# First layer: projection ahead of the scores, SwiGLU and division behind the last maxima; last two sequences: products by token tiles in ring banks

## What was changed

First layer, on TensorE: in unit 3 the projection of the pass before is issued ahead of the scores. On VectorE its gating is issued ahead of the maxima of unit 3, and `normalise(n, 0)` (the division of the attention's first half) moves from the end of unit 6 to unit 7, behind that unit's maxima and behind the first SwiGLU step.

Last two sequences (passes 14 and 15): the projection of pass 15 goes to two ring banks, one for each tile of 128 tokens, and VectorE gates and adds it; the down product of pass 14 goes to a ring bank, with the transpose of pass 15's second norm inside it, and VectorE gates it later; the low part of pass 15's hidden layer is computed by VectorE; its down product goes to two ring banks by token tile, and is gated, added and stored by tile.

```diff
@@ TensorE
+            def project_last(n):
+                pe.wait_ge(o_ok.sem, o_ok.at(n, UNITS))
+                for t in range(TT):
+                    bank, full = claim(pe, "pj", n, t)
+                    for k in range(KO[1]):
+                        ins = mm(bank[:, 0:D], osb[:, o_tile(n, k), t * P:(t + 1) * P], wo[1][:, k, :], start=(k == 0), stop=(k == KO[1] - 1))
+                    ins.then_inc(full, 1)
@@ hidden_second: the bank R
-                    pe.wait_ge(dng_ok.sem, dng_ok.at(n - 1, 1))
+                    if n < LAST:
+                        pe.wait_ge(dng_ok.sem, dng_ok.at(n - 1, 1))
+                    else:
+                        pe.wait_ge(a_ok.sem, a_ok.at(n - 1, 1))
+            def down_part(bank, n, t, k, to):
+                for e, (x, w) in enumerate([(hact_high, w2_high), (hact_low, w2_high), (hact_high, w2_low)]):
+                    ins = mm(bank[:, to:to + D], x[:, k, t * P:(t + 1) * P], w[:, k, :], start=(k + e == 0), stop=(k + e == HID[1] + 1))
+                return ins
+            def down_beside(n, m):
+                pe.wait_ge(al_ok.sem, al_ok.at(n, 4))
+                bank, full = claim(pe, "dn", n)
+                for t in range(TT):
+                    for k in range(HID[1]):
+                        if (t, k) == (TT - 1, 2):
+                            turned("h2T", m, xn2, xn2_ok)
+                        ins = down_part(bank, n, t, k, t * D)
+                ins.then_inc(full, 1)
+            def down_last(n):
+                for t in range(TT):
+                    bank, full = claim(pe, "dn", n, t)
+                    for k in range(HID[1]):
+                        if t == 0 and k % 2 == 0:
+                            pe.wait_ge(al_ok.sem, al_ok.at(n, k // 2 + 1))
+                        ins = down_part(bank, n, t, k, 0)
+                    ins.then_inc(full, 1)
...
                     for m in first(n):
                         if u % 2 == 0:
                             scores_T(m, u // 2)
+                    if u == 3:
+                        for m in first(b):
+                            project_first(m)
                     for m, v in unit_at(n, u + 5):
                         for m in first(m):
                             if u % 2:
                                 scores(m, v // 2)
...
                     if u in (1, 2):
                         for m in second(b):
-                            project_second(m, u - 1)
+                            if m < LAST:
+                                project_second(m, u - 1)
+                            elif u == 1:
+                                project_last(m)
                     if u in (3, 4):
                         for m in second(d):
-                            down_second(m, u - 3)
+                            if m < LAST - 1:
+                                down_second(m, u - 3)
+                            elif u == 3 and m < LAST:
+                                down_beside(m, b)
+                            elif u == 3:
+                                down_last(m)
...
                     if u == 3:
-                        for m in first(b):
-                            project_first(m)
                         for m in coming(n):
                             turned("xnT", m, xn, xn_ok)
...
                         for m in second(b):
-                            turned("h2T", m, xn2, xn2_ok)
+                            if m < LAST:
+                                turned("h2T", m, xn2, xn2_ok)
@@ SyncE: the store of pass 15
+                        for t in range(TT):
+                            sp.wait_ge(yl_ok, t + 1)
+                            sp.dma_start(y_dst[m - NB][:, t, :], X[:, m - NB, t, :]).then_inc(stored, 16)
@@ GpSimd: add_projected, low_hidden and add_down no longer for pass 15
...
@@ VectorE
+            def add_last(n):
+                dve.wait_ge(x2_ok.sem, x2_ok.at(n, 0))
+                dve.wait_ge(g1_in.sem, g1_in.at(n, 16))
+                dve.wait_ge(xr_ok.sem, xr_ok.at(n, 1))
+                for t in range(TT):
+                    bank = filled(dve, "pj", n, t)
+                    v.tensor_tensor(pg[:, t, :], bank[:, 0:D], g1[:, 1, :], ALU.mult).then_inc(pl_ok, 1)
+                    dve.wait_ge(pl_ok, t + 1)
+                    ins = v.tensor_tensor(X[:, n % NB, t, :], X[:, n % NB, t, :], pg[:, t, :], ALU.add)
+                ins.then_inc(x2_ok.sem, 1)
+            def low_hidden_last(n, i):
+                dve.wait_ge(ah_ok.sem, ah_ok.at(n, i + 1))
+                v.tensor_tensor(hact_low[:, 2 * i:2 * i + 2, :], hact[:, 2 * i:2 * i + 2, :], hact_high[:, 2 * i:2 * i + 2, :].bitcast(F32),
+                                ALU.subtract).then_inc(al_ok.sem, 1)
+            def finish_last(n):
+                dve.wait_ge(y_ok.sem, y_ok.at(n, 0))
+                dve.wait_ge(g2_in.sem, g2_in.at(n, 16))
+                dve.wait_ge(x2b_ok.sem, x2b_ok.at(n, 1))
+                for t in range(TT):
+                    bank = filled(dve, "dn", n, t)
+                    v.tensor_tensor(dg[:, t, :], bank[:, 0:D], g2[:, 0, :], ALU.mult).then_inc(dl_ok, 1)
+                    dve.wait_ge(dl_ok, t + 1)
+                    v.tensor_tensor(X[:, n % NB, t, :], X[:, n % NB, t, :], dg[:, t, :], ALU.add).then_inc(yl_ok, 1)
...
                     if u == 3:
                         for m in second(b):
-                            gate_projected(m)
+                            if m < LAST:
+                                gate_projected(m)
+                            else:
+                                add_last(m)
                     if u == 6:
                         for m in second(b):
                             halve_tokens2(m)
+                        for m in second(d):
+                            if m == LAST - 1:
+                                gate_down(m)
...
                     if u == 5:
+                        for m in second(b):
+                            if m == LAST:
+                                norm2(m)
                         for m in second(d):
-                            gate_down(m)
+                            if m < LAST - 1:
+                                gate_down(m)
+                            elif m == LAST:
+                                finish_last(m)
                         for m in second(b):
-                            norm2(m)
+                            if m < LAST:
+                                norm2(m)
...
                     if u in (1, 2):
                         for m in second(d):
-                            high_hidden(m, 2 * u - 2)
-                            high_hidden(m, 2 * u - 1)
+                            for i in (2 * u - 2, 2 * u - 1):
+                                high_hidden(m, i)
+                                if m == LAST:
+                                    low_hidden_last(m, i)
...
+                    if u == 3:
+                        for m in first(b):
+                            gate_projected(m)
                     for m, w in unit_at(n, u + 5):
                         for m in first(m):
                             if u % 2:
                                 maxima(m, w)
                                 maxima(m, w + 1)
...
                     if u == 3:
-                        for m in first(b):
-                            gate_projected(m)
                         for m in first(d):
                             swiglu(m, 2)
...
                         for m in first(d):
                             gate_down(m)
+                    if u == 7:
+                        for m in first(b):
+                            swiglu(m, 0)
                         for m in first(n):
                             normalise(m, 0)
-                    if u == 7:
                         for m in first(f):
                             scale_heads(m, 0)
-                        for m in first(b):
-                            swiglu(m, 0)
```

More of the change, by code:

```diff
@@ L32 @@
 RING = 12
+LAST = PASSES - 1
 DVE_CAST = 3
@@ L197, in build @@
         tanh_ok, sw_ok, a_ok = count("tanh_ok", 3, 0), count("sw_ok", 3, 0), count("a_ok", 3, 4)
+        pl_ok, dl_ok, yl_ok = sem("pl_ok"), sem("dl_ok"), sem("yl_ok")
         dng_ok, y_ok = count("dng_ok", 1), count("y_ok", 1)
@@ L208, in free_at @@
                 return mod_ab, n + 1
+            if what == "pj" and n == LAST:
+                return pl_ok, i[0] + 1
             if what == "s1":
@@ L520, in down_second @@
                     pe.wait_ge(al_ok.sem, al_ok.at(n, 4))
-                    pe.wait_ge(pjg_ok.sem, pjg_ok.at(min(n + 1, PASSES - 1), 1))
+                    pe.wait_ge(pjg_ok.sem, pjg_ok.at(n + 1, 1))
                 for k in range(HID[1]):
@@ L670, in _ @@
                 for m in second(n - 2):
-                    sp.wait_ge(y_ok.sem, y_ok.at(m, 1))
-                    sp.dma_start(y_dst[m - NB], X[:, m - NB, :, :]).then_inc(stored, 16)
+                    if m < LAST:
```

(23 more changed lines are left out.)

## The computation

```python
# layer 0: RMS norm, 16 heads of 16, rotary positions, SwiGLU of 682 (padded to 768)
x = x + g_msa * (attention0(modulate(rmsnorm(x, norm1_w), sh, sc)) @ proj_w.T + proj_b)
h2 = modulate(rmsnorm(x, norm2_w), sh_mlp, sc_mlp)
x = x + g_mlp * ((silu(h2 @ w1.T) * (h2 @ w3.T)) @ w2.T)
# layer 1: layer norm, 16 heads of 64, GELU of 1024
x = x + g_msa * (attention1(modulate(layernorm(x), sh, sc)) @ W_out + b_out)
h2 = modulate(layernorm(x), sh_mlp, sc_mlp)
x = x + g_mlp * (gelu(h2 @ W1 + b1) @ W2 + b2)
```

## Where the time went without the edit

| what | value |
|---|---|
| time, median of 3 runs | 918.65 us (918.64 to 920.29) |
| profiled execution, its own time | 919.91 us |
| its span in the profile | 918.1 us |
| busy share of PE / DVE / ACT / POOL | 90% / 65% / 50% / 19% |
| one pass of the first layer (the maxima of unit 7, L1132, at 209.21, 248.02 and 286.82 in the chain) | 38.8 us |
| last projection (L478, pass 15) | 873.65 to 880.81 us |
| down product of pass 14 (L524) | 881.67 to 887.66 us |
| hidden layer of pass 15 (L505) | 894.07 to 901.45 us |
| down product of pass 15 (L524) | 904.73 to 913.41 us |

### Profiler output for the unedited kernel

One profiled execution on the slowest core, in us unless ns is written; L12 is line 12 of the kernel. 1 busy time (PEld: TensorE's weight loads), 2 busy tenths in 40 slices (PEclk: granted clock), 3 DMA queues, 4 the chain that ended last, 5 costly groups with the idle time before them and its releaser, 6 DMA issues.

```text
span 918.1 us, 17553 instructions
## 1 busy us (share of the span) xinstructions
PE 823.7 (90%) x6544; PEld 656.4 (71%) x6544; DVE 599.5 (65%) x1432; ACT 458.8 (50%) x1238; POOL 175.6 (19%) x177
## 2 busy tenths in 40 slices
PE   5747789999999978879998999999999999999866
PEld 1335557777677767667887888888888888888756
DVE  4685775968769473665766677766676676766531
ACT  2225455555463454446545655747456465574511
POOL 1221123222232110001100221211212113012242
PEclk9768799999999999889999999999999999999987
DMA  8340000000000000100000201001000010010100
GB/s 305 95 190 2 1 13 2 19 1 19 19 1 19 2 18 17 47 1 2 18 1 1 70 2 36 1 1 35 1 27 10 2 35 1 12 25 1 35 24 11
DMA packets 12546, 25.74 MB, mean 28 GB/s; under 512 B 2040, under 2 KB 7184, under 8 KB 11952
## 3 DMA queue, kind: packets, MB, share of 16 engines
q1 hardware_dynamic: 12464, 24.63, 7.9%
HBM read 22.46 MB, written 2.16 MB: 27 GB/s over the span
## 4 chain that ended last, share of the span: by engine, by line
PE 73%; DVE 16%; ACT 5%; issue 4%; DMA 1%; POOL 0%; SPq 0%; DVEq 0%; POOLq 0%; ACTq 0%
PE T L352 9%; PE T L375 7%; PE V L457 7%; PE R L478 6%; PE T L364 6%; PE T L489 6%; PE R L524 5%; PE T L394 5%; DVE nm L1132 4%; PE T L505 4%; PE T L331 3%; PE T L513 2%; PE T L405 2%; PE R L443 2%; ACT pt L888 2%
## 5 line engine op out<-in xcount | busy, mean ns | idle before, releaser
L898 ACT ACTIVATE pt<-T,negb 128x256 f32<-128x256 f32 x256 | 117.9, 477 | 32.1 <-DVE negb L1141 32.0
L352 PE MATMUL T<-hx,w_high 128*128 128x256 f32 x512 | 108.7, 295 | 3.5 <-ACT pt L898 1.9
L1132 DVE TENSOR_REDUCE nm<-T 128x2 f32<-128x512 f32 x128 | 79.2, 680 | 46.3 <-PE T L405 46.2
L910 ACT COPY osb<-V 128x256 f32<-128x256 f32 x64 | 24.2, 378 | 156.0 <-PE V L457 156.0
L1166 DVE TENSOR_TENSOR qk<-T,qk 128x512 fp32r<-128x512 f32 x64 | 44.2, 691 | 85.5 <-ACT qk L856 85.2
L888 ACT ACTIVATE pt<-T 128x512 f32<-128x512 f32 x128 | 66.1, 603 | 66.9 <-PE T L428 66.9
L1138 DVE TENSOR_REDUCE negm<-T 128x2 f32<-128x512 f32 x128 | 82.2, 684 | 20.8 <-PE T L364 19.8
L489 PE MATMUL T<-h,ffn 128*128 128x256 f32 x384 | 89.7, 388 | 0.4 <-issue 0.4
L352 PEld LDWEIGHTS T<-hx,w_high 128*128 128x128 f32 x512 | 84.9, 193 | 4.0 <-issue 3.8
L489 PEld LDWEIGHTS T<-h,ffn 128*128 128x128 f32 x384 | 72.4, 193 | 11.3 <-issue 0.6
L364 PE MATMUL T<-qk 64*128 64x256 f32 x768 | 63.9, 300 | 13.2 <-DVE qk L1166 13.2
(11 more groups left out here) (164 smaller groups left out, 1744.8 us busy)
## 6 DMA issues: line engine op xcount, KB each, us to landing
g<-gates SPq DMA_DIRECT2D x24, 256.0 KB, 3.4
w_raw<-in_W_qkv SPq DMA_DIRECT2D x1, 3072.0 KB, 10.1
X<-in_x SPq DMA_DIRECT2D x8, 256.0 KB, 10.1
out<-X SPq DMA_DIRECT2D x8, 256.0 KB, 2.3
w_raw<-in_adaT SPq DMA_DIRECT2D x2, 768.0 KB, 6.1
w_raw<-in_W_mod SPq DMA_DIRECT2D x2, 768.0 KB, 9.8
wo<-in_W_out SPq DMA_DIRECT2D x1, 1024.0 KB, 12.2
g<-gates SPq DMA_DIRECT2D x8, 128.0 KB, 2.9
```

The costliest lines, as they stand in the source:

```text
L352: ins = mm(bank[:, q * NTOK:(q + 1) * NTOK], w[:, k, c:c + P], hx[:, n % 2, x, k, :], start=(k + j == 0), stop=(k + j == FT + 1))
L898: ins = a.activation(weight(n, 2 * u + hh)[:, c], bank[:, c], ACT.Exp, bias=negb[:, u % 2, hh, t:t + 1], scale=SCALE[1], accum_out=rsum[:, ...
L1132: v.tensor_reduce(nm[:, u // 4, :, col], bank[:, :].rearrange("p (t k) -> p t k", t=TT), AX.X, ALU.max, negate=True).then_inc(max_ok.sem, 1)
```

## A guess before measuring

First-layer passes were taken as bound by VectorE from unit 5's maxima to unit 1's and by TensorE for most of the rest, the end by one chain: 918.65 - 4 - 8.5 = 906.1 us, between 900.5 and 911.5.

## On the chip

The edit saved 1.3% of the run time.

The kernel takes 906.76 us (median of 4 runs, 904.59 to 908.03) against 918.64 us before. The ratio is 0.9872 with a 95% interval of 0.9838 to 0.9905: 8.7 to 14.9 us faster. The profiled execution has a span of 906.1 us against 918.1 us.

What follows compares the result with a forecast made beforehand.

Steps and rivals of the forecast that it cites:

- the first layer: First-layer passes: division moved and projection issued earlier, together some 0.5 us in each of eight passes, 4 us saved.
- the last two sequences: End of the kernel, passes 14 and 15, where everything lies on one chain: together 8.5 us saved.
- The second norm: End of the kernel: without pass 14's down product and gating in between, the norm starts 4 us earlier.
- A down product that starts on the pieces already there: End of the kernel: starting before the low part is done saves some 3 us.
- One tile gated, added and stored at the end: End of the kernel: one tile gated and added on VectorE, and a store of half the size, save 1.5 us.
- the step that failed: First-layer division moved behind unit 7's maxima: unit 1's maxima still end near 218.02, leaving 0.2 us a pass.
- The other small step: First layer, unit 3: the projection fills the 0.44 us TensorE waits for the heads; VectorE has idle time behind later scores.
- the rival that the prediction had put aside: First layer: unit 3's scores, 1.5 us later, delay every pass, costing 12 us, 922 us total; chance of slower 0.04.

Runs made afterwards that it cites:

- the front half of the change: Kernel before, with only pass 15's projection by token tiles added by VectorE, pass 14's down product in a ring bank, second norm ahead of its gating: 911.85 us, ratio 0.9911.

## Looking back

### Why the prediction was right, and where it was right by accident

The forecast was 906.1 us, and 906.76 us was measured. The sum held, its two terms did not: 4 us were expected from the first layer and 8.5 us from the last two sequences. In the traces the end gave 15.0 us and the stretch with the first layer cost 4.3 us. These errors of 6.5 and 8.3 us go opposite ways, and that they nearly cancel is luck.

The main cause of the gain is the end of the kernel. With the change to the last two sequences alone, the kernel took 904.09 us, 0.9844 of the time before (0.9813 to 0.9875), 13.2 us less by the medians; with the first-layer part added it took 906.76 us, 0.9872 of the time before. The intervals of these two overlap, but the traces agree with the sign: with the whole change, the stretch from the first maxima to the last projection is 4.3 us longer than before.

The end, term by term, from the traces, where it is 15.0 us shorter:

- The second norm was expected 4 us earlier, because it no longer waits for the down product of the sequence before and its gating. It follows the last projection after 3.05 us in place of 7.49, 4.4 us earlier. Right in size, but only 3.2 us of it is that wait: before, the last operation that the norm needs (on GpSimd, 884.37 to 885.07) had ended 3.2 us ahead of the norm's start at 888.30. The other 1.2 us is the way from the projection to that point, 3.03 us in place of 4.26, now that VectorE gates and adds the projection by tile; the forecast did not count it.
- A down product that starts on the pieces already there was expected to save 3 us. The stretch from the hidden layer to the end of the down product shrank by 5.55 us; of that, 2.65 us is the product at the full clock (8.68 us against the 6.03 us that its 48 matmuls took at 1.00 when TensorE was kept busy ahead of them), which leaves 2.9 us. Right.
- One tile gated, added and stored at the end was expected to save 1.5 us; from the down product to the end it is 3.03 us in place of 4.69, 1.66 us less. Right.
- What the sum left out is TensorE's clock, about 4 us. Before, the granted clock was 0.79 in the hidden layer and 0.65 in the last down product, behind 3.18 and 3.28 us without a matmul. After, it is 1.00, and the transposes, the hidden layer and the down product are 0.2, 1.4 and 2.7 us shorter. When the idle stretches of the kernel before were filled with 66 matmuls whose results nobody reads and nothing else was changed, both products fell to 6.0 us and the kernel to 914.69 us, 0.996 of the time before (0.9942 to 0.9977), or 3.7 us less by the ratio (2.6 us by the medians, 3.8 us in the trace's end). With the front half of the change alone, TensorE stood idle for 4.53 us ahead of the down product, and this took 8.47 us at 0.67, although the clock had been 1.00 until then. Within the last down product of the kernel before, the granted clock was 0.50 up to 910.60 us and 1.00 from 911.80 us on; a matmul of 256 columns starts 0.12 us after the one before at the full clock and 0.21 us at the low one. The Trainium skill's page "TensorE: Matmul & The Clock Gate", section "What's actually happening", names two levels of a clock gate, 2.4 and 1.2 GHz; the trace agrees, with granted clocks of 1.00 and 0.50 of 2.4 GHz.
- It also left out 1.8 us of collisions: the norm takes 0.75 us in place of 1.68, a copy 0.44 in place of 1.32, and GpSimd's additions, which ran beside them before, no longer do. That these are the reason is inferred from the overlap; no run isolates this part.

4.4, 2.9 and 1.66 us make 9.0 us, close to the 8.5 expected; 4.2 us of clock and 1.8 us of collisions are the rest of the 15.0.

The first layer was the step that failed: the prediction said that VectorE's work up to the maxima of unit 1 "is the same, in another order", so that these maxima would still end at the same point. They did not. In a full pass the maxima of unit 1 came 1.3 us later against that work, 0.4 us of it a new wait of the SwiGLU for its second product, and about 1 us from more collisions with GpSimd: two multiplications of VectorE, 0.42 us each when alone, took 0.95 and 1.49 us, 1.60 us lost, where before one of 0.67 us took 1.31, 0.64 us lost. The reason is GpSimd's queue together with the new order: GpSimd's addition of the down product stands behind an operation that waits for the first scaling of the heads. Before, the SwiGLU step, which GpSimd does not slow (0.68 us either way), lay between the first scaling and the second; now the second scaling follows at once, and both of GpSimd's operations fall on it. TensorE then waited 2.15 us for the maxima, its clock fell to 0.63 over the next 4.6 us, and the 16 transposes there took 3.50 us in place of 2.06. A pass became 40.7 us, not the 38.3 us expected. The early passes, in which TensorE waits long for VectorE anyway (7.26 us at one place before, 5.43 us after), gained 2.6 us, which is why the whole stretch lost only 4.3 us. With GpSimd's addition put ahead of the waiting operation, and VectorE's order left as the change has it, the multiplication took 0.41 us, the pass 38.25 us, and the kernel 897.49 us.

The Trainium skill's page "SBUF — State Buffer", section "Who interferes with whom", states that VectorE and GpSimd share a pair of ports under an exclusive lock; that a VectorE operation with two inputs in SBUF contends with a GpSimd operation that reads SBUF; and that a reduction on this chip never does. The trace agrees: the two slow multiplications end some 0.28 us after GpSimd's operations end (255.65 after 255.37, 257.06 after 256.78), and the maxima take 2.48 us with GpSimd's addition beside them, in the kernel where that addition was put first.

The other small step held in the main: the projection fills the 0.44 us that TensorE waited for the heads, and alone it shortens the full passes by 0.55 us. But the rival that the prediction had put aside, scores 1.5 us later that delay the maxima and with them TensorE, is true of one early pass, which became 3.9 us longer, most of it because the granted clock fell to 0.63 at two places where it had been 1.00; alone this part made the kernel 0.27% slower (0.1 to 0.45%). Why only there was not isolated.

### What to carry to other kernels

When an operation moves on one engine, follow the queues of the others: an operation that did little harm can come, behind something that waits for the moved one, to run beside work that it slows more. Idle time of TensorE can be paid twice, once as the wait and again as a low clock on what follows: in this tail, 3.28 us of idle time were followed by a product that took 2.65 us longer. Read the granted clock behind each wait, since not every wait was followed by a low one. A total that comes true is no proof of its terms: only the halves of a change, run apart, show which one pays.

### What the runs showed of the hardware

In a first-layer pass the granted clock was 0.63 over the 4.6 us behind an idle time of 2.15 us; behind 1.08 us in the same place it was 1.00. The length of the wait is not all: in early passes of the kernel before, 2.15 us were followed by 1.00 and 1.54 us by 0.63. VectorE's multiplications of two SBUF operands took 0.95 and 1.49 us in place of 0.42 beside GpSimd's operations, while the SwiGLU step and the maxima, which read PSUM, kept their 0.68 and 2.48 us. And adding 66 matmuls whose results nobody reads made the kernel 0.4% faster.
